# Third layer: the side work of a slot is put at other visits

**Trace summary.** How to read it: one execution, slowest core, us unless ns; L and a number is a source line. 1 busy time by engine, 2 the same in 40 slices (tenths; PEclk the granted TensorE clock), 3 DMA queues, 4 the chain that set the end, 5 groups by cost and what they waited for, 6 DMA issues and landing times. The chain is left out here.

```text
span 4273.5 us, 57459 instructions
## 1 busy us (share of the span) xinstructions
PE 3827.7 (90%) x19776; PEld 2677.7 (63%) x19776; DVE 2246.5 (53%) x4756; ACT 1604.6 (38%) x2985; POOL 789.9 (18%) x441
## 2 busy tenths in 40 slices
PE   7999589998999989879999899997969988748996
PEld 2333278887788867668888788876723333235663
DVE  5777255556555555355555555555356666322331
ACT  2777433322333222133222332223126666613342
POOL 2221121111211112121111211113122232220000
PEclk8999799999999999989999899998979999879998
DMA  6675321010111001120110210101065555246663
GB/s 193 193 206 161 109 58 45 22 44 26 44 45 40 27 28 50 45 89 28 39 44 6 65 44 23 44 5 63 26 192 148 164 157 146 73 147 152 155 162 88
DMA packets 258954, 362.84 MB, mean 85 GB/s; under 512 B 29216, under 2 KB 139200, under 8 KB 258256
## 3 DMA queue, kind: packets, MB, share of 16 engines
q1 hardware_dynamic: 239216, 341.96, 28.1%
q10 hardware_dynamic: 19584, 18.88, 1.3%
HBM read 255.59 MB, written 105.17 MB: 84 GB/s over the span
## 5 line engine op out<-in xcount | busy, mean ns | idle before, releaser
L1374 DVE TENSOR_REDUCE l_nmax<-l_R 128x2 f32<-128x1024 f32 x512 | 608.7, 1220 | 287.3 <-PE l_R L1167 285.6
L1883 ACT ACTIVATE l_probs<-l_S,l_nmax 128x257 f32<-128x257 f32 x512 | 244.4, 477 | 1064.4 <-DVE l_nmax L1990 1064.4
L1285 ACT ACTIVATE l_pT<-l_R 128x1024 f32<-128x1024 f32 x512 | 510.8, 1025 | 213.3 <-PE l_R L1178 208.7
L1990 DVE TENSOR_REDUCE l_nmax<-l_S 128x1 f32<-128x257 f32 x512 | 214.7, 419 | 244.6 <-PE l_S L1813 241.5
L1813 PE MATMUL l_S<-l_k,l_q 128*128 128x257 f32 x1024 | 305.7, 379 | 4.1 <-DVE l_q L1972 4.1
L1475 PE MATMUL l_G<-l_wv_hi,l_ctx_hi 128*128 128x256 f32 x1024 | 300.6, 294 | 0.0
L1167 PE MATMUL l_R<-l_ks,l_qs 48*128 48x512 f32 (+1 forms) x1024 | 236.4, 464 | 62.6 <-ACT l_pT L1285 23.6
L1476 PE MATMUL l_G<-l_wv_lo,l_ctx_hi 128*128 128x256 f32 x1024 | 284.1, 277 | 0.0
L1477 PE MATMUL l_G<-l_wv_hi,l_ctx_lo 128*128 128x256 f32 x1024 | 284.0, 277 | 0.0
L1929 POOL TENSOR_TENSOR l_wq_lo<-l_raw_wq,l_wq_hi 128x1024 fp32r<-128x1024 f32 x32 | 76.2, 2381 | 1045.3 <-ACT l_wq_hi L1869 1045.3
L1831 PE MATMUL l_V<-l_pT,l_v 128*128 128x256 f32 x1024 | 265.0, 381 | 3.3 <-DVE l_pT L2004 3.3
(11 more groups left out here) (208 smaller groups left out, 8240.1 us busy)
## 6 DMA issues: line engine op xcount, KB each, us to landing
l_parts<-l_hi SPq DMA_DIRECT2D x128, 256.0 KB, 3.2
l_qs<-l_parts SPq DMA_DIRECT2D x64, 384.0 KB
l_ks<-l_parts SPq DMA_DIRECT2D x64, 384.0 KB
l_parts<-l_lo SPq DMA_DIRECT2D x64, 256.0 KB, 5.8
l_o_rows<-l_oT SPq DMA_DIRECT2D x64, 256.0 KB, 8.1
l_raw_wk<-in_L_xattn_wk_dram SPq DMA_DIRECT2D x32, 512.0 KB
l_raw_wv<-in_L_xattn_wv_dram SPq DMA_DIRECT2D x32, 512.0 KB, 7.1
l_raw_wq<-in_L_xattn_wq_dram SPq DMA_DIRECT2D x32, 512.0 KB
```

What stands on the lines that cost most here:

```text
L1285: act.activation(pT[:, k % NP, :, :], ring[ring_at["E", n, u] % RING][:, :, :], ACT.Exp, scale=SCALE).then_inc(expd, 1)
L1374: dve.tensor_reduce(nmax[:, hp // 4, hp % 4, :, qt], ring[ring_at["S", n + 1, u] % RING][:, :, :], AX.X, ALU.max, negate=True)\
L1883: act.activation(probs[:, s % 4, :], S[s % 2][:, 0:KEYS], ACT.Exp, bias=nmax[:, s % 4:s % 4 + 1], accum_out=rsum[:, s % 4:s % 4 + 1]).then ...
L1990: dve.tensor_reduce(nmax[:, s % 4:s % 4 + 1], S[s % 2][:, 0:KEYS], AX.X, ALU.max, negate=True).then_inc(maxed, 1)
```

**Starting point.**

| what | before |
|---|---|
| median of three runs | 4279.42 us (4275.36 to 4283.13) |
| profiled execution, its own time | 4275.28 us |
| its span in the trace | 4273.5 us |
| TensorE matmuls busy in the span | 3827.7 us (90%) |
| VectorE busy | 2246.5 us (53%) |
| ScalarE busy | 1604.6 us (38%) |
| GpSimd busy | 789.9 us (18%) |

**Task.**

```python
q = jnp.einsum('oc,bct->bot', Wq, x) + bq[None, :, None]
k = jnp.einsum('oc,bct->bot', Wk, kv) + bk[None, :, None]
v = jnp.einsum('oc,bct->bot', Wv, kv) + bv[None, :, None]
...
attn = jax.nn.softmax(attn, axis=-1)
mean = jnp.einsum('bhqk,bhkd->bhqd', attn, v)
ex2 = jnp.einsum('bhqk,bhkd->bhqd', attn, v * v)
std = jnp.sqrt(jax.nn.relu(ex2 - mean * mean))
...
xn = _masked_instance_norm(x, mask)
out = (xn * std + mean) * mask.astype(x.dtype)
```

**Patch.** One table of the third layer is replaced. The number of value products in a slot stays 32, and every projection and maxima tile is computed once, as before. The visits of the other engines' work stay where they were.

```diff
     if l2:
-        VISITS = {0: "O", 3: "O", 5: "q0a", 7: "q0b", 10: "O O O O m1", 13: "k0", 15: "O O", 18: "O O", 21: "O",
-                  23: "q1", 26: "k1", 29: "O O O", 32: "v0", 33: "O O", 36: "O O", 39: "O O", 42: "O O", 44: "m0 O",
-                  46: "v1", 48: "O", 51: "O O", 54: "O O", 57: "O O", 60: "O", 62: "O"}
+        VISITS = {1: "q0", 4: "O", 6: "m1 O", 9: "k0a", 10: "O O O O", 13: "O", 15: "O", 18: "O O", 21: "k0b O O", 24: "q1",
+                  26: "O", 29: "k1", 31: "O", 34: "O O", 37: "O", 39: "O", 42: "v0", 44: "O O", 47: "O O", 49: "m0 O O O O",
+                  52: "v1", 53: "O", 55: "O O", 58: "O", 60: "O", 62: "O"}
```

**Effect.** Run time stayed within half a per cent, down by 0.24%.

The new table makes the kernel a little faster: 4274.65 us, the median of 20 runs, where the kernel before took 4284.93 us in 20 runs beside it. The ratio is 0.9976, with a 95% interval from 0.9967 to 0.9985, or some 10 us less; 28 us less had been forecast. One run of each kernel took far longer (7683.38 and 5048.76 us); the ratio and its interval rest on the other 19 of each.

What follows compares the result with a forecast made beforehand. TensorE was taken to set the pace of a third-layer slot, with only its gaps to win or lose. 2 + 1 + 3 - 2 = 4 us a slot over seven slots, 28 us, gave 4251 us, range 4226 to 4283.

Steps and rivals of the forecast that it cites:

- the two gaps: TensorE's waits in a third-layer slot, at the roots and where v1 waits for m0's maxima; each to win 3 us.
- wait for the clip: VectorE reaches the clip some 4 us sooner and waits for GpSimd, stopping maxima and ring; takes back 2 us a slot.
- The gap at the roots: TensorE stands while ScalarE changes tables for roots; 2 us a slot won, 1 more from slow matmuls, about 1 stays.
- The wait of v1 for m0: v1 waiting for the maxima of m0 in G goes: 2 us a slot, and 1 to 2 us for slow v1.
- the slow v1: v1's matmuls run slowly behind its wait, 3.68 us against 1.99 us for v0; 1 to 2 us a slot won.
- The sum of what is won: Gains a slot at the roots, 2 + 1 us, and at v1's wait for m0, 3 us, before the clip's loss.
- slow matmuls: Matmuls behind a gap run slowly; closing the roots' gap wins 1 us more a slot.
- way to end slower: Clip's wait grows by the full 4 us, slow matmuls follow, roots keep their gap: 2 us a slot lost, 4293 us; chance slower 0.16.

**Why the prediction was wrong.**

**The main cause.** The new table closed the two gaps that it was meant to close, and a longer wait for the clip took most of the gain back. The clip is VectorE's step that needs GpSimd's variance of the values; while VectorE waits for it, no maxima are taken, and the ring of three PSUM tiles that TensorE's scores share stands. With the clip moved from visit 43 to 47 and nothing else, the new table takes 0.9897 of the time before, 44 us less, instead of 0.9976, 10 us less (each ratio is to the kernel before in the same session, and the two intervals, 0.9881 to 0.9912 and 0.9967 to 0.9985, lie apart). So the clip at visit 43 costs the new table 34 us (0.79% of 4280), or 5.7 us in each of the six slots that have scores and a clip. The forecast had 2 us a slot for it, 14 us in all.

**The gap at the roots: right, and worth more than forecast.** The forecast was that four products and v1 beside the roots would win 3 us a slot and leave about 1 us. TensorE's wait for the exponentials fell from 3.57 to 1.35 us in the slot looked at, and from 22.0 to 9.4 us in the layer. The matmuls behind it got faster as forecast: in the 3.6 us behind this wait the granted clock was 0.50 to 0.70 in five slots of the kernel before, and 1.00 in four slots of the kernel after. With the clip at visit 47 in both, the new table is 29 us faster than the old one, where 21 had been forecast. In those two traces four slots in a row take 68.0 to 68.1 us from root to root with the old table and 63.9 us with the new one, 4.1 us less each. The forecast counted seven slots; the trace before has the wait at the roots in six, of 3.55 to 3.58 us, and the seventh of its waits, 0.66 us, lies elsewhere.

The two loads of a table stay in the gap; they cost 1.28 us each in the trace. The Trainium skill, "ScalarE: Activation LUTs", section "What ACT_TABLE_LOAD costs", gives about 1283 ns for one, and the trace agrees.

**The wait of v1 for m0: right that it goes, but sized too high.** It was to go, for 3 us a slot or 21 us, and it went, 12.8 us to none. But it stood in five slots only, and v1 ran slowly behind it in two of them (3.53 and 3.68 us) and at 1.99 us in the other three; the forecast put the slow v1 of the one slot that it read into all seven. And moving the clip behind m0 takes this wait away in the old table as well, and gains 14.5 us there: it was the wait for the clip in another place. So the new table alone did not keep it as a gain; it became a wait of the ring.

**The sum of what is won: near, in part by luck.** Root and m0 together were put at 42 us. The new table with the clip moved takes 44 us less than before, but these are 29 us for the table and 14.5 us that the clip's move wins in the old table too, so one term was too low and the other too high. Taken in this order, 29 and 14.5 won and 34 lost make the 10 us measured; the forecast had 21, 21 and 14.

**The clip: the term that was mis-sized.** The forecast said that VectorE would come to the clip some 4 us sooner and wait there, since five products fewer stand between the inversion of the sums and the clip. It came 3.0 us sooner, 17.2 instead of 20.2 us behind the inversion in five of six slots, while the clip started 22.5 us behind it in the mean of six, before and after. So the wait did grow, from 2.2 us in the mean to 5.7 us. The failed step is the next one, that only 2 us a slot of this would reach the end; 5.7 us did. TensorE's own waits for the maxima are 5.1 us in the mean of these six slots. It has work for the first 2.4 us of VectorE's wait (in the slot looked at VectorE is idle from 3433.72 us on, TensorE from 3436.15 us on), but behind the clip come the clip itself, 0.69 us, and a maximum, 1.2 us, before the ring moves. The cover at the start and this tail nearly cancel, so 5.06 us of VectorE's wait became 4.51 us of TensorE's. The forecast's 2 us has no such tail in it.

The slow matmuls behind such a wait are the second part: in the slot looked at eight matmuls of the products took 3.63 us at a granted clock of 0.50 instead of 1.91 us at 1.00, 1.7 us more. In all six slots the clock behind the wait was low, 0.50 in four and 0.61 and 0.64 in two. 5.1 and 1.7 are 6.8 us at most, over the 5.7 us timed, and the traced execution was a long one. The forecast had named these slow matmuls as a gain at the gaps won, and as a cost at the clip only in its way to end slower. The Trainium skill, "TensorE: Matmul & The Clock Gate", Part 1, says that the array's clock is 1.2 GHz by default and 2.4 GHz when activity releases it; the trace agrees, with 0.50 behind a stretch in which TensorE was busy for 0.15 of 4.60 us.

**What sets the clip, as far as it is shown.** Two runs shortened VectorE's wait for the clip without touching the clip. With the first two products of a slot put back to visits 0 and 3 it fell from 5.7 to 2.3 us; with the reciprocals queued ahead of the maxima it was gone. In the first of them VectorE came to the clip as soon as with the new table, but the clip itself could start 19.1 instead of 22.5 us behind the inversion; in the slot looked at the reciprocals were issued 0.6 us after their inversion had ended, where it was 4.0 us with the new table and 3.9 us before. So the length of the chain to the clip depends on when SyncE's queue comes to the reciprocals, and it was this long before the change too. That the products moved away are what brings VectorE there sooner is read from the two traces; no run tested it alone. Neither run is faster than the new table beyond its interval (ratios 0.9976 and 0.9970). In the second the maxima came late, and TensorE waited 19.4 us for them; in the first it stays open why the time did not follow the wait.

**What to carry to other kernels.**

When work is moved to fill one gap, look at what filled the stretch that it leaves: if a chain through DMAs and another engine sets the length of that stretch, the gap opens there. Here VectorE took no maxima while it waited 5.06 us for such a chain. So a step of low urgency goes as late as its consumer allows; here four visits were worth 34 us with the new table and 14.5 us with the old one. Two changes that meet in one wait are to be timed together and apart, since their gains do not add.

**What the runs showed of the hardware.**

In these traces SyncE issues its transfers in the order of the program, so one that the kernel lets wait for an earlier store holds back all behind it. In the trace of after, the fetch of the maxima waited for their store to land 13 times, up to 6.3 us, with the reciprocals queued behind it (the waits of SyncE's queue, 3240 to 3720 us: total, times, longest).

```profile
SPq L997 <- DMA l_maxima<-l_max_lo: 49.4, 13, 6.3
```

In the slot looked at the reciprocals were issued 4.0 us after their inversion had ended: 2.0 us passed until that fetch began, and 2.0 us while the queue issued it and the parts of k0. With the reciprocals put ahead of the fetch they went out within 0.1 us.
